# Preparing tokens and weights for a first attention: all ahead of it, or within its steps

### Which function is being tuned?

```python
def attn_a(x, w_qkv, w_fproj, b_fproj, w_out, b_out):      # 16 heads of 64
    q, k, v = heads(split(x @ w_qkv.T))
    fenc = fourier @ w_fproj.T + b_fproj
    q = q * cos + rotate_half(q) * sin + fenc
    k = k * cos + rotate_half(k) * sin + fenc
    attn = softmax(einsum('bhid,bhjd->bhij', q, k) * 64 ** -0.5)
    return merge(einsum('bhij,bhjd->bhid', attn, v)) @ w_out.T + b_out

def ffn(x, w1, b1, w2, b2):                                # binarize: mean(|w|) of a row * sign(w)
    h = gelu(x @ binarize(w1).T + b1)
    return h @ binarize(w2).T + b2

x = x + attn_a(layernorm(x), ...)
x = x + ffn(layernorm(x), ...)
x = x + attn_b(layernorm(x), ...)                          # chunked attention, 16 heads of 8
x = x + ffn(layernorm(x), ...)
```

### What was edited?

The preparation ahead of step 0 is cut to block 0 and weights 0 to 3. Block b+1 is prepared within the steps of batch b: ScalarE normalises it in the steps of residue 2 and 3 (half a block each), and in the step of residue 4 TensorE transposes it into `side`, ScalarE takes the high half and VectorE the low half from there. In that step `values(g, 1)` runs ahead of the output projection, which waits for the low half. Statistics, moments, the inverse roots (in three parts for blocks 1 to 7), weights 4 to 7, the addition of the output bias, and the preparation of the feed-forward and second attention weights (`dve_later`, cut into ten pieces) are spread over single steps. The loads for those later weights are issued after the partner copies of step 1, and the rest of x is loaded by the other queue. The rotation of step 0 and one of its low halves move from GpSimd to VectorE, both rotations of step 1 run on GpSimd.

```diff
+    PARTS = ((0, 4), (4, 8), (8, 20), (20, 32))
...
+    def bank(self, n):
+        return self.first_bank if n == 0 else self.side
...
     def sp_loads(self, sp):
...
+        sp.dma_start(self.w_raw[:, 1:4, :], d["w_a"][:, 1:4, :]).then_inc(self.w_next_in, 16)
+        sp.dma_start(self.x_all[:, TPB:TILES, :], d["x"][:, TPB:TILES, :]).then_inc(self.x_rest_in, 16)
+        sp.dma_start(self.w_raw[:, 4:A_PAIRS, :], d["w_a"][:, 4:A_PAIRS, :]).then_inc(self.w_rest_in, 16)
         sp.dma_start(self.b_out[:], d["b_out_a"]).then_inc(self.out_bias_in, 16)
-        sp.dma_start(self.w_raw[:, 1:A_PAIRS, :], d["w_a"][:, 1:A_PAIRS, :]).then_inc(self.w_rest_in, 16)
+
+    def sp_later(self, sp):
...
     def act_loads(self, act):
         act.dma_start(self.x_all[:, 0:TPB, :], self.d["x"][:, 0:TPB, :]).then_inc(self.x_first_in, 16)
-        act.dma_start(self.x_all[:, TPB:TILES, :], self.d["x"][:, TPB:TILES, :]).then_inc(self.x_rest_in, 16)
...
+        def next_block(g):
+            return g.batch + 1 if g.residue == 4 and g.batch + 1 < BLOCKS else None
+        def scales_second_layer(g):
+            return g.residue == 4 and g.batch + 1 == BLOCKS
...
             def shift(g, u, own):
...
-                    if n == 1:
-                        pe.wait_ge(prep.xt_ready, BLOCKS)
-                        pe.wait_ge(prep.alpha_taken, 1)
...
             def project_out(g):
                 pe.wait_ge(ot_copied, g.number)
+                if next_block(g) is not None:
+                    pe.wait_ge(prep.xt_ready, next_block(g) + 1)
+                if scales_second_layer(g):
+                    pe.wait_ge(prep.alpha_taken, 1)
...
                 by_heads(g, 3)
+                if next_block(g) is not None:
+                    pe.wait_ge(ot_copied, g.number)
+                    prep.pe_turn(pe, next_block(g))
+                if scales_second_layer(g):
+                    pe.wait_ge(ot_copied, g.number)
+                    prep.pe_alpha(pe)
+                if g.residue == 4 and g.there():
+                    values(g, 1)
                 if not g.first(4):
                     project_out(g)
-                if g.there():
+                if g.residue != 4 and g.there():
                     values(g, 1)
...
@@ ScalarE, in step(g) @@
+                if 4 <= g.number + 4 < A_PAIRS:
+                    prep.act_weights(act, g.number + 4)
...
                     exps(g, 3)
+                    if next_block(g) is not None:
+                        prep.act_hi(act, next_block(g))
                     probs_hi(g, 3)
+                if g.residue in (2, 3) and g.batch + 1 < BLOCKS:
+                    half = 2 * (g.residue - 2)
+                    prep.act_apply(act, g.batch + 1, range(half, half + 2))
+                if g.at(9):
+                    prep.act_later(act)
...
@@ SyncE @@
                 for which in range(2):
                     move_partners(n, which)
+                if n == 1:
+                    prep.sp_later(sp)
...
@@ GpSimd, in step(g) @@
+                if g.at(2):
+                    prep.pool_rstd(pool, 1)
+                if g.at(10):
+                    prep.pool_rstd(pool, 2)
+                if g.at(34):
+                    prep.pool_rstd(pool, 3)
...
+                if 4 <= g.number + 4 < A_PAIRS:
+                    prep.pool_weights(pool, g.number + 4)
...
+                if g.at(2):
+                    prep.pool_bias(pool, 0)
+                if g.residue == 5 and g.batch + 1 < BLOCKS:
+                    prep.pool_bias(pool, g.batch + 1)
...
@@ VectorE, in step(g) @@
                 if nxt.there():
                     maxima(nxt, 1)
+                if next_block(g) is not None:
+                    prep.dve_lo(dve, next_block(g))
+                if scales_second_layer(g):
+                    prep.dve_alpha(dve)
+                if g.residue == 4 and g.there():
+                    normalise(g, 0)
                 if not g.first(4):
                     add_out(g)
-                if g.there():
+                if g.residue != 4 and g.there():
                     normalise(g, 0)
+                if g.at(0):
+                    prep.dve_stats(dve, [1])
+                if g.at(1):
+                    prep.dve_moments(dve, 1)
+                if 2 <= g.number < 5:
+                    prep.dve_stats(dve, [g.number])
+                if g.at(9):
+                    prep.dve_moments(dve, 2)
+                if 10 <= g.number < 20:
+                    prep.dve_later(dve, g.number - 10)
+                if 29 <= g.number < 32:
+                    prep.dve_stats(dve, [g.number - 24])
+                if g.at(33):
+                    prep.dve_moments(dve, 3)
...
@@ VectorE, ahead of step 0 @@
-            prep.dve_stats(dve, [4, 5, 6, 7])
-            prep.dve_moments(dve, 1)
+            rotate(dve, 0, at(0))
+            times_cos(at(1), 0, "q")
             rotate(dve, 1, at(0))
...
             times_cos(at(1), 1, "k")
...
+            rotated_lo(dve, at(0), 1)
             maxima(at(0), 0)
...
             maxima(at(0), 1)
-            prep.dve_later(dve)
             run(dve, step)
```

More of the change, by code:

```diff
@@ L149, with __init__ @@
 class Prepare:
-    def __init__(self, nc, ctx, d, x_all, ident, minus_half, wa, wf, wb, turn_banks, four_bank, alpha_bank):
+    PARTS = ((0, 4), (4, 8), (8, 20), (20, 32))
+    def __init__(self, nc, ctx, d, x_all, ident, minus_half, wa, wf, wb, first_bank, side, four_bank):
         s = Space(nc, ctx, "p")
@@ L155, in __init__ @@
         self.wa, self.wf, self.wb = wa, wf, wb
-        self.turn_banks, self.four_bank, self.alpha_bank = turn_banks, four_bank, alpha_bank
+        self.first_bank, self.side, self.four_bank = first_bank, side, four_bank
         self.w_raw = s.sb("w_raw", [P, A_PAIRS, KINDS * P], F32)
@@ L189, in __init__ @@
         self.w_first_in = s.sem("w_first_in")
+        self.w_next_in = s.sem("w_next_in")
         self.w_rest_in = s.sem("w_rest_in")
@@ L221, in part_of @@
     def part_of(self, n):
-        return 0 if n == 0 else 1
+        return [first <= n * TPB < end for first, end in self.PARTS].index(True)
     def part(self, p):
-        return slice(0, TPB) if p == 0 else slice(TPB, TILES)
+        return slice(*self.PARTS[p])
+    def bank(self, n):
+        return self.first_bank if n == 0 else self.side
     def sp_loads(self, sp):
@@ L235, in sp_loads @@
             sp.dma_start(wa["sin"][:, half, :], d["sin"][half]).then_inc(self.tables_in, 16)
+        sp.dma_start(self.w_raw[:, 1:4, :], d["w_a"][:, 1:4, :]).then_inc(self.w_next_in, 16)
+        sp.dma_start(self.x_all[:, TPB:TILES, :], d["x"][:, TPB:TILES, :]).then_inc(self.x_rest_in, 16)
+        sp.dma_start(self.w_raw[:, 4:A_PAIRS, :], d["w_a"][:, 4:A_PAIRS, :]).then_inc(self.w_rest_in, 16)
         sp.dma_start(self.b_out[:], d["b_out_a"]).then_inc(self.out_bias_in, 16)
-        sp.dma_start(self.w_raw[:, 1:A_PAIRS, :], d["w_a"][:, 1:A_PAIRS, :]).then_inc(self.w_rest_in, 16)
+    def sp_later(self, sp):
+        d, wa, wf, wb = self.d, self.wa, self.wf, self.wb
         for to, name in ((wa["wo"], "wo_a"), (self.w1_raw, "w1"), (self.w1t_raw, "w1t"), (self.w2t_raw, "w2t"),
@@ L296, in dve_apply, with act_apply @@
                               self.rstd[:, c:c + 1], ALU.subtract, ALU.mult).then_inc(self.normed_ready[n % 2], 1)
-    def act_apply(self, act, n):
+    def act_apply(self, act, n, tiles):
         act.wait_ge(self.shift_ready, self.part_of(n) + 1)
         at_least(act, self.turned, n - 1)
-        for t in range(TPB):
+        for t in tiles:
             c = n * TPB + t
@@ L309, in pe_turn @@
         pe.wait_ge(self.normed_ready[n % 2], TPB * (n // 2) + TPB)
-        at_least(pe, self.xt_ready, n - 1)
         for t in range(TPB):
-            last = pe.transpose(self.turn_banks[n % 2][:, t * P:(t + 1) * P], self.normed[:, n % 2, t, :], self.ident[:])
+            last = pe.transpose(self.bank(n)[:, t * P:(t + 1) * P], self.normed[:, n % 2, t, :], self.ident[:])
         last.then_inc(self.turned, 1)
@@ L316, in act_hi @@
         act.wait_ge(self.turned, n + 1)
-        act.activation(self.wa["xt_hi"][:, n * BLOCK:(n + 1) * BLOCK], self.turn_banks[n % 2],
+        act.activation(self.wa["xt_hi"][:, n * BLOCK:(n + 1) * BLOCK], self.bank(n),
                        ACT.Copy).then_inc(self.hi_ready, 1)
@@ L322, in dve_lo @@
         dve.wait_ge(self.hi_ready, n + 1)
-        dve.tensor_tensor(self.wa["xt_lo"][:, at], self.turn_banks[n % 2], self.wa["xt_hi"][:, at],
+        dve.tensor_tensor(self.wa["xt_lo"][:, at], self.bank(n), self.wa["xt_hi"][:, at],
                           ALU.subtract).then_inc(self.xt_ready, 1)
@@ L338, in act_weights @@
         raw, hi, _ = self.weights(n)
-        act.wait_ge(self.w_first_in if n == 0 else self.w_rest_in, 16)
+        act.wait_ge(self.w_first_in if n == 0 else self.w_next_in if n < 4 else self.w_rest_in, 16)
         act.activation(hi, raw, ACT.Copy, scale=WSCALE).then_inc(self.w_hi_ready, 1)
```

(115 more changed lines are left out.)

8 lines of the change are left out of this document (removed).

### What did one profiled run look like?

How to read it: one execution, slowest core, us unless ns; L and a number is a source line. 1 busy time by engine, 2 the same in 40 slices (tenths; PEclk the granted TensorE clock), 3 DMA queues, 4 the chain that set the end, 5 groups by cost and what they waited for, 6 DMA issues and landing times. The chain is left out here.

```text
span 1227.3 us, 47205 instructions
## 1 busy us (share of the span) xinstructions
PE 1090.6 (89%) x19882; PEld 816.8 (67%) x19882; DVE 1031.5 (84%) x1686; ACT 938.5 (76%) x1283; POOL 790.2 (64%) x691
## 2 busy tenths in 40 slices
PE   1379999999999999999999999999868789889788
PEld 0256777777777777777777777777746566666567
DVE  5589999999999999999999999999677578787663
ACT  2569989989899898989989899899535466666453
POOL 3759888888888888898888888888143111111131
PEclk9999999999999999999999999999989899999989
DMA  6011112112121111211112121121000011111001
GB/s 232 17 36 42 49 37 50 41 41 50 37 52 40 44 48 39 51 39 47 44 39 52 37 50 42 41 50 37 2 1 16 24 42 29 29 42 39 3 18 52
DMA packets 38425, 51.59 MB, mean 42 GB/s; under 512 B 12166, under 2 KB 19366, under 8 KB 37960
## 3 DMA queue, kind: packets, MB, share of 16 engines
q1 hardware_dynamic: 35240, 44.64, 13.9%
q10 hardware_dynamic: 2976, 3.94, 1.0%
HBM read 6.58 MB, written 2.10 MB: 7 GB/s over the span
## 5 line engine op out<-in xcount | busy, mean ns | idle before, releaser
L928 DVE TENSOR_TENSOR ah_pt_lo<-ah_turned,ah_pt_hi 128x1024 f16<-128x1024 f32 x256 | 312.2, 1219 | 37.6 <-ACT ah_pt_hi L746 37.3
L921 DVE TENSOR_REDUCE ah_neg_max<-ah_scores 128x2 bf16<-128x1024 f32 x256 | 310.8, 1214 | 0.0
L739 ACT ACTIVATE ah_turned<-ah_turned 128x1024 f32<-128x1024 f32 x256 | 261.2, 1020 | 26.2 <-PE ah_turned L618 26.2
L746 ACT ACTIVATE ah_pt_hi<-ah_turned 128x1024 f16<-128x1024 f32 x256 | 262.0, 1023 | 8.1
L660 PE MATMUL ah_pv<-ah_v_hi,ah_pt_hi 128*128 128x65 f16 x2048 | 213.9, 195 | 1.2 <-DVE ah_heads_out L936 1.0
L661 PE MATMUL ah_pv<-ah_v_lo,ah_pt_hi 128*128 128x64 f16 x2048 | 212.0, 192 | 0.0
L662 PE MATMUL ah_pv<-ah_v_hi,ah_pt_lo 128*128 128x65 f16 x2048 | 210.8, 193 | 0.0
L660 PEld LDWEIGHTS ah_pv<-ah_v_hi,ah_pt_hi 128*128 128x128 f16 x2048 | 184.6, 97 | 21.7 <-issue 1.3
L529 POOL TENSOR_TENSOR ah_sin_part<-ah_sin_part,aw_sin 128x512 f32<-128x512 f32 x126 | 159.9, 1269 | 57.3 <-DMA ah_sin_part<-ah_qk_full 56.6
L661 PEld LDWEIGHTS ah_pv<-ah_v_lo,ah_pt_hi 128*128 128x128 f16 x2048 | 187.5, 98 | 0.7
L662 PEld LDWEIGHTS ah_pv<-ah_v_hi,ah_pt_lo 128*128 128x128 f16 x2048 | 187.6, 97 | 0.0
(11 more groups left out here) (245 smaller groups left out, 2526.2 us busy)
## 6 DMA issues: line engine op xcount, KB each, us to landing
ah_sin_part<-ah_qk_full SPq DMA_DIRECT2D x512, 64.0 KB, 2.1
b_k_stack<-b_k_hi SPq DMA_DIRECT2D x64, 32.0 KB, 2.0
out_x<-m_x_all SPq DMA_DIRECT2D x8, 256.0 KB, 2.0
m_x_all<-in_x ACTq DMA_DIRECT2D x1, 1792.0 KB, 8.7
b_q_stack<-b_q_hi ACTq DMA_DIRECT2D x56, 32.0 KB, 1.9
p_w_raw<-in_w_a SPq DMA_DIRECT2D x1, 1344.0 KB, 11.1
b_k_stack<-b_k_lo SPq DMA_DIRECT2D x32, 32.0 KB, 2.1
b_q_stack<-b_q_lo SPq DMA_DIRECT2D x32, 32.0 KB, 2.0
```

Of the source, the lines that this page charges most:

```text
L739: act.activation(turned[:, u % 2, :, :, :], turned[:, u % 2, :, :, :], ACT.Exp).then_inc(exp_ready, 1)
L746: act.activation(pt_hi[:, u, :, :, :], turned[:, u % 2, :, :, :], ACT.Copy).then_inc(pt_hi_ready, 1)
L921: dve.tensor_reduce(neg_max[:, u, :], scores[:], AX.X, ALU.max, negate=True).then_inc(max_ready, 1)
L928: dve.tensor_tensor(pt_lo[:, u, :, :, :], turned[:, u % 2, :, :, :], pt_hi[:, u, :, :, :], ALU.subtract).then_inc(pt_split, 1)
```

### What were the times without the change?

| what | value |
|---|---|
| median of 3 runs | 1227.36 us (1225.21 to 1228.42) |
| the profiled execution's own time | 1229.17 us |
| its span | 1227.3 us |
| busy share of the span | PE 89%, VectorE (DVE) 84%, ScalarE (ACT) 76%, GpSimd (POOL) 64% |
| granted TensorE clock, mean | 0.985 |
| TensorE busy from 0 to 60 us | 16.8 us |
| VectorE, from the first of the later pieces (L380) to the scaling (L410) | 63.48 to 69.78 us |

### Faster or slower?

About level: a run takes 0.47% more time than it did.

| | before | changed |
|---|---|---|
| median of 20 runs | 1228.13 us (1224.61 to 1230.02) | 1233.18 us (1229.22 to 1239.40) |
| ratio | | 1.0047, 95% interval 1.0035 to 1.0059 |
| profiled execution: time, span, mean clock | 1229.17 us, 1227.3 us, 0.985 | 1238.20 us, 1236.4 us, 0.977 |

The kernel became slower by 0.5%, a small difference, but clear of the noise. The changed kernel's profiled execution is one of the slower of its 20; its trace shows some 5 us more than the median, and the text says where.

What follows compares the result with a forecast made beforehand. The first exponential's start was taken to set the kernel's end, with TensorE and VectorE nearly full in the steps. 36 us gained less 26 paid back made 10 us: 1217 us expected, between 1202 and 1230.

Steps and rivals of the forecast that it cites:

- the early start: Before attention's first step: first exponential near 31 us instead of 71.62, about 40 us gained, 36 after 4 given back.
- what comes back: Work moved into the attention steps: 26 us in all, set against the 36 us gained ahead of them.
- the small preparation on VectorE: In the steps: statistics, moments and 6.3 us of later pieces, about 14 us of VectorE work, charged at 7 us.
- the scaling and the other pieces: Within the steps: scaling of the second layer and the ScalarE pieces of step 9, charged at 2 us.
- the crowded first steps: Steps 0 to 3: GpSimd's rotations and four weight splits, plus later loads ahead of step 2's partners, take back about 4 us.
- Half absorbed: In the steps: VectorE's idle time absorbs half of about 14 us of statistics, moments and later pieces, leaving 7 us.
- A block: Ahead of the output projection: transposition and low part in series on the side bank, about 1.6 us each, 11 us together.
- Normalising on ScalarE: In the steps: 1.63 us a block, ScalarE about 10% idle, so half is charged, 6 us.
- The other side: Insertions stall TensorE and VectorE in turn: blocks 4 us each, nothing absorbed, 55 us against 36, 1246 us; slower 0.12.

### Why was the prediction wrong?

The prediction was 1217 us, ten less than before; measured were 1233.18 us, five more. The net gain of the early start was forecast well, and one term of what comes back was far too small.

**Main cause.** The 64 steps of the attention pay back more than the early start gives: 47.2 us against 36.6 in the profiled execution. The step of the prediction that failed is the price of the small preparation on VectorE. Statistics, moments and the pieces for the later weights were put down at 14 us of VectorE work, half absorbed, hence 7 us, with 2 us for the scaling and the other pieces and 4 us for the crowded first steps. The steps that hold the small pieces or follow them became 24.1 us longer. The work was priced at the length that it had where it stood before; moved behind a working GpSimd it is longer. Many of these operations (tensor_tensor on two SBUF buffers, tensor_scalar from SBUF to SBUF), when they come up while a GpSimd operation runs, last until that one ends, and GpSimd works through most of a step. In step 33, one of three with moments, three of the eight short operations were held, and the eight took 3.81 us instead of 1.03, with the next projection waiting behind them. With GpSimd's rotations and low halves cut to one column around these steps, and VectorE's work untouched, that step fell from 16.15 to 13.37 us, by just these 2.78 us, and the kernel to a ratio of 0.9972, about 9 us less than the changed kernel. With statistics, moments and roots of blocks 1 to 7 left out the kernel fell to 0.9916, about 16 us less.

**The early start: right in sum, in part by luck.** A first exponential near 31 us, less 4 us given back in the first steps, made 36 us. It came at 35.03 instead of 71.62 us, 36.6 us, 4 us later than forecast, and the first steps gave back something on top: 2.9 us in steps 0 to 3 even without statistics and moments. That the gain is real shows in the kernel that leaves out statistics, moments, roots and the transposed blocks, with the output projection ahead of the values again: ratio 0.9804, 24 us faster, with nearly every step from 20 on at 12.73 us. What is missing to 36 us is paid in its steps 0 to 19 and 60, 11.6 us in its profiled execution.

**Half absorbed: neither shown nor refuted.** With GpSimd cut, 1.03 us of moments at the end of a step lengthened it by 0.64 us, and 0.86 us of statistics lengthened steps 29 to 31 by 0.36. But moved ahead, to a place of step 33 where GpSimd was idle, the same moments lengthened the step by their full 1.03 us. How much is absorbed depends on the place; the greater error was the size of the work.

**A block: size nearly right, sum not.** Seven times 1.6 us was put down for transposition and low half in series on the side bank, the one PSUM bank that all projections pass through. The two rows it went by, 1.12 and 0.69 us, add up to 1.81, and the high half that ScalarE takes between them was left out; on the other hand the transposition took 0.66 us in step 36 and not 1.12. That 1.6 came near is in part luck. Without the series a step of that kind fell from 14.98 to 13.27 us, so it costs 1.70, 12 us in all; by the times the kernel without it was about 10 us faster than the changed one (ratio 0.9965). Left out of the sum was also that the values move ahead of the output projection: in steps without the block that costs 0.55 us, gone when the projection stands first again. And in three of these steps of the profiled execution the granted clock averaged 0.90, which added about 4 us; in two of the three, executions of other kernels with the same blocks did not show it.

**Normalising on ScalarE: too dear.** Six us were charged; steps with half a block on ScalarE take 12.73 us as before, with ScalarE 12.23 us busy instead of 11.46. In these steps it fits in the idle time entirely.

**The other side.** The named way to a slower kernel was a block at 4 us and nothing absorbed. The kernel became slower in another way: a block cost 2.25 us with the moved values, and chains of short operations took nearly four times their own length.

Not settled: how the 24.1 us divide between holding, the operations' own time and TensorE's clock. The cut of GpSimd took about 9 us away, some of it clock. It left the first four steps as they were; there the moments took 4.07 us in step 1, held in the same way, but GpSimd also splits weights in these steps, and no run cut its work there.

### What carries over to other kernels?

A piece of work that moves into a loop is not priced by its duration where it stood: look at what the neighbour engines do in the place where it goes. VectorE operations of the held kinds (tensor_tensor on two SBUF buffers, tensor_scalar within SBUF), placed beside a GpSimd that works without a pause, can cost up to one GpSimd operation each: of eight short ones three or four were held in each of three steps. In a gap of GpSimd the same chain cost its own time, and other work of the preparation, the normalising on ScalarE, cost nothing. And before a bank is given one more user, write down the order of its users: what stands in series there can lengthen the step by nearly its whole length (here 1.70 us by a transposition of 0.66, a high half of 0.60 and a low half of 0.69 us).

### What did the runs show of the hardware?

- A held VectorE operation counts as busy: step 33 shows 15.42 us of VectorE work instead of 11.79, while 12.64 are enough with GpSimd's operations cut to one column. A busy share can hide a wait.
- The hold works the other way round too. In step 14 a VectorE operation on two SBUF buffers starts at 245.04 us, as GpSimd turns to its next operation: VectorE's takes its own 0.68 us, and GpSimd's 1.82 us, where the same operation takes 1.27 in step 33.
- Moved ahead in the step, to a place where GpSimd pauses for 1.26 us in step 33, the moments took 1.02 us there; in step 1, where it does not pause in that place, 5.5.
- Step 33's hold leaves TensorE 2.86 us without work at one stretch, up to 503.39 us. Behind that, in step 34, the granted clock is 0.87: from 504 to 506 us it is 0.50, the lower of its two levels, 1.2 GHz. The step takes 0.72 us more. With the hold gone the clock of both steps is 1.00.
- The changed kernel's times spread over 10.2 us in 20 runs, those of the kernel before over 5.4; its two slowest have the mean clock 0.977, its fastest 0.983.
